# A graph network kernel: all tail counts ahead of the sums, the last round between them, first layers on row halves, first destinations loaded by position

**Profile.** The page is one execution under the profiler, slowest core; times in us unless marked ns, Lnnn a source line. Parts: engine busy times, 40 slices in busy tenths (PEclk is TensorE's granted clock), DMA queues, the critical chain, the costliest instruction groups (busy, mean ns, idle before and its releaser), DMA issues.

```text
span 3393.9 us, 81985 instructions
## 1 busy us (share of the span) xinstructions
PE 2841.8 (84%) x29569; PEld 2189.2 (65%) x29582; DVE 2058.4 (61%) x3384; ACT 1623.5 (48%) x2588; POOL 2412.4 (71%) x2536
## 2 busy tenths in 40 slices
PE   4976768889888889889888898898997988997886
PEld 3754455667666676667667676676775766775664
DVE  4975544656656666656666666566666666665443
ACT  2443344455455455455455454554554554554431
POOL 2327777777777777777777777777777777777773
PEclk9986788999999999999999999999999999999996
DMA  5536677888888898889888888888888888888885
GB/s 125 173 138 166 198 234 233 246 256 269 250 264 265 237 274 271 247 263 282 235 269 272 246 270 259 253 269 246 273 269 241 272 271 241 269 275 232 278 256 142
DMA packets 437379, 825.72 MB, mean 243 GB/s; under 512 B 258515, under 2 KB 261395, under 8 KB 436321
## 3 DMA queue, kind: packets, MB, share of 16 engines
q0 software_dynamic: 160448, 491.29, 48.5%
q1 hardware_dynamic: 260613, 326.59, 31.8%
q10 hardware_dynamic: 15920, 2.48, 0.4%
HBM read 766.09 MB, written 56.77 MB: 242 GB/s over the span
## 4 chain that ended last, share of the span: by engine, by line
PE 36%; POOL 24%; DMA 19%; issue 12%; DVE 4%; ACT 3%; SPq 1%; DVEq 1%; ACTq 0%; POOLq 0%
POOL gat_f L880 17%; PE ps L1876 14%; DMA over<-msg_table 13%; PE ps L1850 5%; PE ps L1826 5%; DMA gat_f<-msg_table,idx 4%; POOL x_sb L880 4%; POOL hT L880 3%; PE ps L2005 2%; PE ps L1861 2%; PE ps L1838 2%; ACT over L1004 2%; PE ps L1942 2%; PE ps L1952 1%; PE ps L1933 1%
## 5 line engine op out<-in xcount | busy, mean ns | idle before, releaser
L880 POOL DMA_INDIRECT gat_f<-msg_table,idx x1664 | 1575.0, 947 | 593.1 <-issue 493.0
L1876 PE MATMUL ps<-over 128*128 128x272 bf16 x7056 | 927.8, 290 | 146.0 <-DMA over<-msg_table 108.6
L1876 PEld LDWEIGHTS ps<-over 128*128 128x128 bf16 x7056 | 702.9, 102 | 344.1 <-issue 119.3
L994 ACT ACTIVATE over<-ps 128x392 uint8<-128x392 f32 x816 | 404.3, 496 | 788.1 <-PE ps L1861 785.3
L1004 ACT ACTIVATE over<-over 128x1088 bf16<-128x1088 uint8 x336 | 761.2, 2265 | 16.0 <-issue 14.5
L1457 DVE TENSOR_TENSOR over<-ps,over 128x128 f32 x311 | 90.7, 292 | 1109.5 <-PE ps L1838 921.8
L1850 PE MATMUL ps<-onehots 128*128 128x294 bf16 x3224 | 533.6, 311 | 36.2 <-DVE over L1457 29.2
L1445 DVE TENSOR_TENSOR onehots<-ps,key 128x2352 bf16<-128x2352 int16 x403 | 553.1, 1372 | 0.0
L1443 DVE TENSOR_TENSOR onehots<-ps,slo 128x1024 bf16<-128x1024 f32 x403 | 489.9, 1216 | 5.5 <-DVE over L1489 4.1
L880 POOL DMA_INDIRECT hT<-msg_table,idx x412 | 393.0, 954 | 125.5 <-issue 122.8
L880 POOL DMA_INDIRECT x_sb<-msg_table,idx x412 | 392.1, 952 | 125.5 <-issue 119.7
(11 more groups left out here) (234 smaller groups left out, 2449.1 us busy)
## 6 DMA issues: line engine op xcount, KB each, us to landing
over<-msg_table SPq DMA_DIRECT2D x168, 768.0 KB
over<-msg_table SPq DMA_DIRECT2D x168, 576.0 KB
count_table<-cnt SPq DMA_DIRECT2D x403, 73.5 KB
c_batch<-count_table SPq DMA_DIRECT2D x154, 178.5 KB
gat_f<-msg_table,idx POOLq DMA_INDIRECT x1664
msg_table<-onehots SPq DMA_DIRECT2D x24, 768.0 KB, 3.2
hT<-msg_table,idx POOLq DMA_INDIRECT x412
x_sb<-msg_table,idx POOLq DMA_INDIRECT x412
```

Of the source, the lines that this page charges most:

```text
L880: pool.indirect_dma_start(rows_of(i % SLOT, k), None, msg_table, bass.IndirectOffsetOnAxis(ap=idx[:, i, k:k + 1], axis=0))\
L994: act.activation(dense[side][:, slot:slot + GROUP, :].rearrange("p s h -> p (s h)"), ps[:, 5, 0:2 * HILO], ACT.Copy).then_inc(win_kept, 1)
L1876: last = pe.matmul(ps[:, 1 + half, 0:2 * SLOTS], rows_in[:, q % 2, j, at:at + P], staged[:, q % 2, j, :], start=(q == 0 and j == 0 and par ...
```

**Starting point.**

| what | value |
|---|---|
| median of 3 runs | 3402.82 us (3401.47 to 3408.31) |
| the profiled execution's own time | 3395.71 us |
| its span | 3393.9 us |
| busy PE / DVE / ACT / POOL | 84% / 61% / 48% / 71% |
| chain that ended last | PE 36%, POOL 24%, DMA 19%, issue 12%, DVE 4%, ACT 3%, SPq 1% |

**Computes.**

```python
def _L0_gnn_ref(x, edge_index, ...):            # 12500 nodes x 16, 412500 edges, HID = 256
    h = jax.nn.relu(x @ pre_w1 + pre_b1) @ pre_w2 + pre_b2
    src, dst = (edge_index[0], edge_index[1])
    msg = jax.nn.relu(h[src] @ conv_w + conv_b)
    agg = jax.ops.segment_sum(msg, dst, num_segments=h.shape[0])
    h = jnp.concatenate([h, agg], axis=-1)
    out = jax.nn.relu(h @ post_w1 + post_b1) @ post_w2 + post_b2
    return jnp.tanh(out)

def _L1_gnn_ref(x, edge_index):
    row, col = edge_index[0], edge_index[1]
    tmp = jnp.take(jnp.take(x, col, axis=0), col, axis=0)
    return jax.ops.segment_sum(tmp, row, num_segments=x.shape[0])

edge_index = jnp.stack([src, dst])              # dst is sorted
h = jnp.maximum(_layernorm(x, axis=-1), 0.0)
x = x + _L0_gnn_ref(h, edge_index, ...)
h = jnp.maximum(_layernorm(x, axis=-1), 0.0)
x = x + _L1_gnn_ref(h, edge_index)
```

**Patch.** The counts of the last three supertiles come ahead of their sums, on TensorE and on ScalarE, so the tail of `count_table` can be stored and loaded earlier. The 7 batches of the last round stand between the sums, 3 behind the first and 4 behind the second. The check of the counts (`guard`) moves from behind the branch into the tail. `hb` is added to `x1_all` in two parts, the large one ahead of the last unit's network. In the prelude one call of `z` computes both units of a group, and the products of the two units, on rows 0 to 63 and 64 to 127 of TensorE, alternate. The two transfers that write `first_list` come after four weight loads instead of before, and their views have the position in the block (32) outermost instead of the block (23, or 1).

```diff
--- before.py
+++ after.py
@@ -596,15 +596,15 @@
             load_x(0)
             load_square(w2, pre_w2, fuse_loaded)
             load_x(1)
-            edge_firsts = dst_flat[DENSE_FROM * 16 * SUPER:UNITS * 16 * SUPER]\
-                .rearrange("(b n e) -> b n e", n=16 * TILES, e=P)[:, 0:DENSE * TILES, 0]
-            listed = first_list.rearrange("(b n) -> b n", n=DENSE * TILES)
-            sp.dma_start(listed[0:DENSE_UNITS, :], edge_firsts).then_inc(firsts_listed, 16)
-            sp.dma_start(listed[DENSE_BLOCKS - 1:, :], edge_firsts[DENSE_UNITS - 1:, :]).then_inc(firsts_listed, 16)
             load_square(conv, conv_w, fuse_loaded)
             load_square(post_h, post_w1[0:HID, :], fuse_loaded)
             sp.dma_start(b2[:, :], pre_b2.rearrange("(k p) -> p k", p=P)).then_inc(fuse_loaded, 16)
             sp.dma_start(conv_b_wide[:, :], conv_b.partition_broadcast(P)).then_inc(fuse_loaded, 16)
+            edge_firsts = dst_flat[DENSE_FROM * 16 * SUPER:UNITS * 16 * SUPER]\
+                .rearrange("(b n e) -> b n e", n=16 * TILES, e=P)[:, 0:DENSE * TILES, 0]
+            listed = first_list.rearrange("(b n) -> b n", n=DENSE * TILES)
+            for here, there in ((listed[0:DENSE_UNITS, :], edge_firsts), (listed[DENSE_BLOCKS - 1:, :], edge_firsts[DENSE_UNITS - 1:, :])):
+                sp.dma_start(here.rearrange("b n -> n b"), there.rearrange("b n -> n b")).then_inc(firsts_listed, 16)
             sp.wait_ge(pool_step, 1)
             for b in range(4):
                 for side in range(2):
@@ -1109,19 +1109,19 @@
                 for v in range(DENSE_PAIRS - 2, DENSE_PAIRS):
                     for e in range(2):
                         unit_between(2 * v + 1 + e, True, v, e, v % 2, more=v < DENSE_PAIRS - 1)
-                copy_sums(GATHERED, 0)
                 copy_counts(SUPERS - 3, 0, PAIRS - 1)
                 pick_h(0, UNITS // 2)
+                copy_counts(SUPERS - 2, 1, PAIRS - 1)
                 relu_q_of(UNITS - 2)
-                copy_sums(GATHERED + 1, 1)
-                copy_counts(SUPERS - 2, 1, PAIRS - 1)
+                copy_counts(SUPERS - 1, 0, PAIRS)
                 tanh_of(UNITS - 2)
                 deviation_of(UNITS - 2)
+                copy_sums(GATHERED, 0)
+                relu_z_of(UNITS - 1)
+                store_h(UNITS - 2)
+                copy_sums(GATHERED + 1, 1)
                 copy_sums(GATHERED + 2, 0)
-                copy_counts(SUPERS - 1, 0, PAIRS)
-                relu_z_of(UNITS - 1)
                 relu_q_of(UNITS - 1, 2 * P)
-                store_h(UNITS - 2)
                 tanh_of(UNITS - 1)
                 deviation_of(UNITS - 1)
                 store_h(UNITS - 1, 2)
@@ -1431,15 +1431,20 @@
                 dve.tensor_copy(idx[:, i, :], src_s[:, ds(t * TILES, TILES)])\
                    .then_inc(idx_staged, 1)
 
+            def build_targets(s, t):
+
+                at = ds(t * TILES, TILES)
+                dve.tensor_tensor(oh_dst[:, s, :, :], iota_ps[:, 0:WINDOW].unsqueeze(1).to_broadcast([P, TILES, WINDOW]),
+                                  adj[:, at].unsqueeze(2).to_broadcast([P, TILES, WINDOW]), ALU.is_equal)\
+                   .then_inc(targets_built, 1)
+
             def build(c, s, t, gathers=True):
 
                 if not isinstance(c, int) or c > 1:
                     dve.wait_ge(task_used, c - 1)
                 at = ds(t * TILES, TILES)
                 if gathers:
-                    dve.tensor_tensor(oh_dst[:, s, :, :], iota_ps[:, 0:WINDOW].unsqueeze(1).to_broadcast([P, TILES, WINDOW]),
-                                      adj[:, at].unsqueeze(2).to_broadcast([P, TILES, WINDOW]), ALU.is_equal)\
-                       .then_inc(targets_built, 1)
+                    build_targets(s, t)
                 dve.tensor_tensor(oh_lo[:, s, :, :], iota_ps[:, 0:P].unsqueeze(1).to_broadcast([P, TILES, P]),
                                   slo[:, at].unsqueeze(2).to_broadcast([P, TILES, P]), ALU.is_equal)
                 dve.tensor_tensor(oh_key[:, s, :, :, :], iota_pairs.unsqueeze(1).to_broadcast([P, TILES // 2, CNT, 2]),
@@ -1583,6 +1588,20 @@
                 dve.wait_ge(m_stored[0], 16 * GROUPS)
                 dve.wait_ge(m_stored[1], 16 * (GROUPS - 1))
 
+            def guard():
+
+                dve.tensor_reduce(bad[:, 6:7], cnt_tops[:, :], AX.X, ALU.max).then_inc(late_step, 1)
...
+                dve.tensor_scalar(flag[:, 1:2], off[:, :], 0.0, None, ALU.is_gt).then_inc(flag_ready, 1)
+
             with dve.If(flag_of(dve, 0) < 1):
                 for o in range(SLOT + 1):
                     stage(o, o, o)
@@ -1671,22 +1690,31 @@
                 o = GATHERED
                 build(LAST - 1, 1, LAST - 1)
                 add(o - 1, supertile_of(SPARSE - 1, UNITS - 1))
-                build(LAST, 0, LAST)
-                add(o, LAST - 2)
+                build(LAST, 0, LAST, False)
                 take_rows(ROUNDS, TAIL)
                 out_of(UNITS - 2)
                 variance_of(1, UNITS // 2 - 1)
                 norm_of(UNITS - 2)
+                dve.wait_ge(sums_done, o + 1)
+                build_targets(0, LAST)
+                for b in range(3):
+                    add_batch(ROUNDS, b, True)
+                add(o, LAST - 2)
+                for b in range(3, BATCHES):
+                    add_batch(ROUNDS, b, True)
+                dve.wait_ge(counts_copied, SUPERS)
+                guard()
                 add(o + 1, LAST - 1)
                 add(o + 2, LAST)
-                for b in range(BATCHES):
-                    add_batch(ROUNDS, b, True)
-                    if b == 1:
-                        out_of(UNITS - 1, 2)
-                    elif b == 4:
-                        variance_of(0, UNITS // 2)
+                early = 4 * (UNITS - 1)
+                dve.wait_ge(sums_loaded, 16)
+                dve.wait_ge(x1_loaded, 16)
+                dve.tensor_tensor(hb[:, 0:early, :], hb[:, 0:early, :], x1_all[:, 0:early, :], ALU.add).then_inc(out_summed, 1)
+                out_of(UNITS - 1, 2)
+                variance_of(0, UNITS // 2)
+                dve.tensor_tensor(hb[:, early:, :], hb[:, early:, :], x_unit[:, 0, 0:BLOCKS - early, :], ALU.add)\
+                   .then_inc(out_summed, 1)
                 norm_of(UNITS - 1)
-                dve.wait_ge(counts_copied, SUPERS)
             with dve.If(flag_of(dve, 0) > 0):
                 prelude_over()
                 general_dve(dve, 0)
@@ -1702,25 +1730,10 @@
                     network_of(0, half_u)
                     network_of(1, half_u)
                 network_of(0, UNITS // 2, 2)
-
-            dve.tensor_reduce(bad[:, 6:7], cnt_tops[:, :], AX.X, ALU.max).then_inc(late_step, 1)
...
-            dve.tensor_scalar(flag[:, 1:2], off[:, :], 0.0, None, ALU.is_gt).then_inc(flag_ready, 1)
+                guard()
+
             with dve.If(flag_of(dve, 1) < 1):
-                dve.wait_ge(x1_loaded, 16)
-                dve.tensor_copy(x1_all[:, 4 * (UNITS - 1):, :], x_unit[:, 0, 0:BLOCKS - 4 * (UNITS - 1), :]).then_inc(late_step, 1)
-                dve.wait_ge(late_step, 7)
-                dve.wait_ge(sums_loaded, 16)
-                dve.tensor_tensor(hb, x1_all, hb, ALU.add).then_inc(out_summed, 1)
-                dve.wait_ge(out_summed, 1)
+                dve.wait_ge(out_summed, 2)
             with dve.If(flag_of(dve, 1) > 0):
                 general_dve(dve, 1)
                 dve.wait_ge(x1_loaded, 16)
@@ -1767,18 +1780,18 @@
             pe.wait_ge(weights_loaded, 16 * WEIGHT_LOADS)
             pe.wait_ge(hT_ready, 1)
 
-            def hidden(g, s, done):
-                rows = slice(4 * F * s, 4 * F * s + 4 * F)
+            def z(g, sides=(0, 1)):
+
+                if g:
+                    pe.wait_ge(zT_ready, 2 * g)
                 for k in range(2):
                     for b in range(4):
-                        last = pe.matmul(ps[:, 2 * s + k, b * P:(b + 1) * P], w1_unit[rows, b, k * P:(k + 1) * P],
-                                         hT[rows, g, :], start=True, stop=True)
-                last.then_inc(done, 1)
-
-            def z(g, s, first=False):
-                if not first:
-                    pe.wait_ge(zT_ready, 2 * g + s - 1)
-                hidden(g, s, z_done)
+                        for s in sides:
+                            rows = slice(4 * F * s, 4 * F * s + 4 * F)
+                            last = pe.matmul(ps[:, 2 * s + k, b * P:(b + 1) * P], w1_unit[rows, b, k * P:(k + 1) * P],
+                                             hT[rows, g, :], start=True, stop=True)
+                            if k == 1 and b == 3:
+                                last.then_inc(z_done, 1)
 
             def bias_and_messages(bank, z_half, b):
 
@@ -1798,19 +1811,15 @@
                     last = bias_and_messages(ps[:, 4 + 2 * s + b // 2, :], zT[:, s, :, :], b)
                 last.then_inc(m_done, 1)
 
-            z(0, 0, True)
-            z(0, 1, True)
```

(80 more changed lines are left out.)

**After the run.** Faster: a run takes 0.7% less time than it did.

The changed kernel takes 3378.31 us (median of 5 runs, 3368.78 to 3384.15) against 3402.56 us before (median of 5, 3400.67 to 3408.31): a ratio of 0.993, 95% interval 0.9917 to 0.9944, 24 us faster. The prediction was 3363 us with a range of 3348 to 3385. Its direction and range held; two of its three terms came out within 1.2 us, the third, 10 us for the tail, did not come at all. The range, 37 us wide, had room for the loss of that term.

The account below looks back on a forecast made before the run. It took SyncE's held queue, the message loop (TensorE, then VectorE) and the tail's counts and last batches to set the end: 3402.8 - 25 - 5 - 10 = 3363 us, between 3348 and 3385 us.

Parts of the forecast that it names:

- The front: Prelude: SyncE's queue, held 26.56 us by the second transfer of first destinations, is freed; whole prelude 25 us earlier.
- the prelude moves up by nearly the hold: Prelude: weights and edge lists come early once the 26.56 us wait on SyncE's queue goes; 25 us gained.
- The message loop: Message loop: row halves take about 1 us per unit from TensorE, then VectorE bounds; 5 us over 150 us.
- The tail: End of kernel: counts first moves the last count's copy to about 3340, the batches' end to about 3364; net 10 us.
- the round trip of `acc`: End of kernel: storing `acc` (4.85 us) and the add of 1.79 us were said to remain on the path.

Follow-up runs that it names:

- second comparison: The changed kernel without any edit, measured again beside the single-part runs: 3368.77 us against 3396.68 us for the kernel before, ratio 0.991.

**Why the prediction held, and where its sum was off.**

**The main cause.** The gain is that of the layout of one small transfer. The list of first destinations is 736 single words, copied from DRAM to DRAM; with the block outermost (23) the pair of transfers held SyncE's queue until 29.7 us, and the weights and edge lists behind it were late by some 26 us. With the position outermost (32), and nothing else changed, the pair took 1.39 us, the first gather came 26.2 us earlier and the kernel took 3368.4 instead of 3396.6 us, ratio 0.9919. The whole changed kernel, in its second comparison, took 3368.8 us: no more was gained than by the layout alone.

That the words sat on few DMA engines is read from the DMA view of the kernel before, 6 to 24 us (each digit the mean busy share of the 16 engines in a slice, in whole tenths):

```profile
DMA  7310111111110111111011110111111111101110
```

Over 8 to 24 us the mean share is 0.12, which is the time of two engines out of 16 (the prediction read it as hardly one). The Trainium skill's page "DMA: Bandwidth & Descriptors", section "Why a DMA increments its semaphore by 16 and not by 1", says that a transfer uses the largest number of engines up to 16 that divides the slowest dimension (one of size 1 left out) of both its access patterns. By that rule 23 gives one engine and 32 gives 16. The trace agrees that few were at work, though its 0.12 is two and not one, and with the short hold after (1.39 us); which engines took the words no run shows. The 26.56 us stand at the second transfer, which has only 32 words. That it stood there because of the 736 words ahead of it is read from the order of the queue; no run changed one of the two alone.

**The front, 25 us predicted.** The step "the prelude moves up by nearly the hold" was right, with 26.2 us for the layout alone. The new place behind four weight loads brought nothing that shows, as far as two profiles tell; no run has the place alone. Against the layout alone, which has the lists in front, the changed kernel starts TensorE 3.3 us earlier (11.85 against 15.13 us), but VectorE's list work (its first step that needs the gathered `rho_i`) starts no earlier, at 35.27 against 34.72, and in the changed kernel the chain of waits runs through that gather.

**The message loop, 5 us predicted.** The step that the row halves free TensorE and VectorE then bounds was right: with the two units' first-layer products alternating on the row halves, and nothing else changed, the first gather came 4.5 us earlier (one profile). 32 products took 2.06 us, as long as 16 took before (2.05), so the halves overlap fully. TensorE fell from 35.2 to 30.9 us of 36, and VectorE with its 35.8 us set 5.82 us per unit instead of 5.97. The Trainium skill's page "TensorEngine Tiling (Array Packing)", section "Performance Considerations", warns that copying out of PSUM may become the bottleneck after a fourfold speedup of TensorE by tiling. Here the speedup of these products was twofold, and it is VectorE as a whole that binds, and the copies out of PSUM are part of its load.

**The tail, 10 us predicted, none measured.** This is the step that failed: that putting the counts first moves the end of the last round's batches to about 3364, with net 10 us gained. With the new tail alone (counts first, the last round between the sums, the final addition in two parts) the kernel took 3398.2 against 3396.6 us, ratio 1.0002 (0.9992 to 1.0013). Three readings were wrong:

- When the counts are back. I moved the last batches' end from 3377.7 to 3364, because the last count could be copied near 3340. Count and copy did come forward, but what TensorE waits for is the counts' way to DRAM and back. In the changed kernel the copy was at 3315.79, 0.2 us behind the end of the last gather's issue, the load at 3323.72, the first batch at 3328.85, after 18.63 us of waiting. With the last count copied to a buffer of its own and its store issued 10 us ahead of the gathers' end, the load was still issued 8.8 us behind it, and the kernel took 3368.0 against 3368.8 us. So it is the landing of the stores, and the prediction's sum had no time for it.
- What stands behind the round. TensorE works in order, and the sums of the last two supertiles were put behind 3 and 7 batches. Before, the last sums began 8.5 us behind the end of the last gather's issue (3353.48 against 3344.98); in the changed kernel 28.0 us (3343.62 against 3315.60).
- What sets the end. I kept the round trip of `acc` through DRAM on the path. It was off it: the load of `sum_table` was issued at 3346.14, and the big add ran at 3350.62, right behind VectorE's last addition of sums. The last sums, two turns of sums (L1847), the network and its norm, all in series behind the round, took 23.4 us from 3343.62 to the end at 3367.0.

The rows behind the first reading, from the changed kernel:

```profile
3294.74 0.37 SPq L678 DMA_DIRECT2D count_table<-cnt  x1
...
3298.22 0.35 SPq L753 DMA_DIRECT2D over<-count_table  x1
...
3298.61 0.39 SPq L678 DMA_DIRECT2D count_table<-cnt  x1
...
3299.03 0.46 SPq L753 DMA_DIRECT2D over<-count_table  x1
...
3315.79 0.42 ACT L984 ACTIVATE cnt<-ps 128x294 bf16<-128x294 f32 x1 [11.22 <-DMA count_table<-cnt]
...
3323.72 0.31 SPq L753 DMA_DIRECT2D over<-count_table  x1
```

The gathers alone did not make a store land late here. The store issued at 3294.74, with gathers issued every 1.25 us, had landed when the load that waits for it was issued at 3298.22, 3.5 us later. The next one, issued at 3298.61, held ScalarE's copy until 3315.79, 17.2 us. What is new there is a pair of early loads from the same table, 955.5 KB each, issued on the same queue at 3298.22 and 3299.03, just ahead of that store and just behind it. They are the likelier cause; no run moved them.

The rows behind the second reading, the last sums before:

```profile
3353.48 2.77 PE L1826 MATMUL ps<-gat_f,onehots 128*64 128x256 bf16 x24
```

and in the changed kernel:

```profile
3343.62 2.77 PE L1835 MATMUL ps<-gat_f,onehots 128*64 128x256 bf16 x24
```

The place of the round is what cost the tail its gain. With the counts still first but the round and the check of the counts put back behind the last sums and the hidden layer, the kernel took 3359.2 against 3396.6 us (ratio 0.9886, 0.9869 to 0.9902), where the changed kernel took 3368.8 (0.991, 0.9887 to 0.9934). That is 9.6 us between medians from two chips; the intervals of the ratios overlap a little, the runs do not (3358.9 to 3359.4 against 3366.1 to 3372.9). The stretch behind the last gather fell to 42.7 us from 48.9 before. So a gain of 6 us was in the tail; the interleaving ate it. The gain lies ahead of the round, where before two of the last three counts stood: the round began 16.7 us behind the last gather's issue (3331.42) instead of 24.1 (3369.04), while from its end to the end of the span it was 16.2 us both times, although the final addition is now in two parts. The early counts were not tried without that addition and the moved check.

**The sum.** Measured parts: 26.2 plus 4.5 for the prelude and nothing for the tail give about 31 us; the profiled pair showed 26.9, the first comparison of medians 24, the second one 28. The prediction's terms add up to 40, and the difference is first of all its 10 us for the tail. The rest is not explained; it is of the size of the scatter: the changed kernel's first five runs lay between 3368.8 and 3384.2 us, and two profiles of it differ by 4.6 us between first and last gather. No run tells where that comes from.

**What to carry to other kernels.**

Look for a transfer that holds its issuing queue far longer than its bytes deserve, and read its outermost dimension: 2.9 KB of single words cost 26 us here, and a rearranged view gave them back. When work that waits on DRAM is moved forward in an in-order engine, place it by when its data lands, not by when its input is sent off; what it jumps ahead of inherits its wait. Once an engine is relieved, count the busy time of the next one in the same stretch: 5 us of 36 saved on TensorE were worth 0.15 us per unit, because VectorE was already at 34.

**What the runs showed that I had not expected.**

The same store of 73.5 KB of counts to DRAM can take a few us or nearly twenty, and large loads beside it on its queue, rather than the gathers, look like the reason. In the changed kernel 3.5 us passed from the issue of such a store (3294.74) to the load that waits for it (3298.22), with gathers under way. With two loads of 955.5 KB issued around the next store on the same queue, 17.2 us passed from that store's issue (3298.61) to the copy that waits for it (3315.79); in the run with the last count copied apart, 19.1 us passed from the last store's issue (3308.73) to the load that waits for all count stores (3327.83). In the changed kernel the last store went out at 3316.3, behind the last gather's issue, and 7.4 us passed until the load at 3323.72. From 3300 to 3308 us the queue of SyncE's transfers moved 1.14 MB and the gathers 0.66 MB, so the small stores shared the DMA engines with both; the large loads are what the case of 3.5 us lacked. Neither holding these loads back nor sending them from another queue was tried.

The Trainium skill's page "Perfetto Trace Analysis", section "DMA Instruction — HWDGE (DVE, Sync)", says that the write that reports a transfer's end can be held up surprisingly long when the target is HBM. The target was the same DRAM table each time here, and the times ran from 3.5 to 19.1 us, so the target alone does not account for the long ones.
